# A local-attention stack: folded value and output projections, windows mixed on the input, scores one step ahead

**Trace summary.** The page is one execution under the profiler, slowest core; times in us unless marked ns, Lnnn a source line. Parts: engine busy times, 40 slices in busy tenths (PEclk is TensorE's granted clock), DMA queues, the critical chain, the costliest instruction groups (busy, mean ns, idle before and its releaser), DMA issues.

```text
span 2911.7 us, 98296 instructions
## 1 busy us (share of the span) xinstructions
PE 2789.5 (96%) x40886; PEld 1832.5 (63%) x40886; DVE 2336.3 (80%) x3830; ACT 1746.4 (60%) x2618; POOL 1680.3 (58%) x1454
## 2 busy tenths in 40 slices
PE   8999999999999999899999999999999999999997
PEld 5556565655665655566656666666666666666665
DVE  6777755774677776998968999889998999898884
ACT  4455555555666665556666666666666666666663
POOL 1000002000466665676767888878887888788882
PEclk9999999999999999999999999999999999999999
DMA  3000000000011111243234434333443343333332
GB/s 97 1 1 1 1 1 3 1 1 10 21 45 46 45 46 31 77 129 79 73 103 106 99 86 114 84 93 88 114 95 91 92 118 91 88 89 83 89 85 66
DMA packets 183114, 188.24 MB, mean 65 GB/s; under 512 B 77517, under 2 KB 130515, under 8 KB 181139
## 3 DMA queue, kind: packets, MB, share of 16 engines
q1 hardware_dynamic: 182675, 181.94, 24.8%
HBM read 61.00 MB, written 6.03 MB: 23 GB/s over the span
## 4 chain that ended last, share of the span: by engine, by line
PE 73%; DVE 10%; issue 5%; POOL 5%; SPq 3%; ACT 3%; DMA 1%; DVEq 0%; POOLq 0%; ACTq 0%
PE ps L1348 13%; PE ps L587 13%; PE ps L1356 5%; PE ps L1400 5%; PE ps L1442 4%; PE ps L1363 4%; PE ps L622 4%; PE ps L600 4%; PE ps L1389 2%; PE ps L1456 2%; PE ps L1409 2%; PE ps L534 2%; PE ps L605 2%; PE ps L1457 2%; DVE nmx L695 2%
## 5 line engine op out<-in xcount | busy, mean ns | idle before, releaser
L1348 PE MATMUL ps<-wqkv,xcT 128*128 128x512 f32 x1152 | 553.2, 603 | 4.7 <-DVE area L1886 1.6
L587 PE MATMUL ps<-xnT,qp 128*128 128x512 f32 (+3 forms) x1280 | 527.1, 543 | 17.2 <-ACT prob L814 16.3
L2030 POOL TENSOR_TENSOR ra<-ra,rb 128x1024 f32<-128x1024 f32 x191 | 452.4, 2375 | 121.9 <-DVE rb L1854 121.0
L814 ACT ACTIVATE prob<-ps,ebias,shift 128x1024 f32<-128x1024 f32 (+7 forms) x384 | 360.3, 955 | 124.0 <-DVE ebias L704 60.4
L822 ACT ACTIVATE probT<-ps 128x512 f32<-128x512 f32 (+3 forms) x384 | 207.9, 541 | 353.6 <-PE ps L600 353.5
L587 PEld LDWEIGHTS ps<-xnT,qp 128*128 128x128 f32 x1280 | 231.7, 191 | 273.6 <-issue 228.5
L2049 POOL TENSOR_TENSOR ra<-ra,rn 128x1024 f32<-128x1024 f32 x192 | 362.3, 1908 | 8.9 <-DVE ra L1946 1.2
L695 DVE TENSOR_REDUCE nmx<-ps 128x1 f32<-128x1024 f32 (+7 forms) x256 | 245.8, 987 | 108.3 <-PE ps L587 93.3
L1348 PEld LDWEIGHTS ps<-wqkv,xcT 128*128 128x128 f32 x1152 | 196.7, 190 | 154.3 <-issue 143.5
L1630 ACT ACTIVATE sq<-ps 128x1024 f32<-128x1024 f32 x192 | 195.6, 1019 | 85.6 <-PE ps L1348 85.3
L1852 DVE TENSOR_TENSOR ra<-ps,tab 128x1024 f32<-128x1024 f32 x192 | 233.6, 1217 | 3.7 <-issue 3.1
(11 more groups left out here) (274 smaller groups left out, 5651.9 us busy)
## 6 DMA issues: line engine op xcount, KB each, us to landing
vw<-vs SPq DMA_DIRECT2D x576, 130.0 KB
vw<-vs SPq DMA_DIRECT2D x384, 65.0 KB
bc<-bc_scratch SPq DMA_DIRECT2D x128, 128.0 KB, 2.9
area<-bc_scratch SPq DMA_DIRECT2D x128, 128.0 KB, 4.3
wqkv<-lwqkv_dram SPq DMA_DIRECT2D x6, 1536.0 KB, 8.6
xc<-xs SPq DMA_DIRECT2D x96, 32.0 KB
wo<-lwo_dram SPq DMA_DIRECT2D x6, 512.0 KB, 9.6
xc<-xs SPq DMA_DIRECT2D x96, 31.8 KB
```

The costliest lines, as they stand in the source:

```text
L587: mm = E.matmul(ps[:, 2 * r + o // 512, 0:w], k.qp[:, group % 2, g % NTH * P:(g % NTH + 1) * P], k.xnT[:, k0 + o:k0 + o + w], start=True, ...
L814: A.activation(k.prob[:, r, 0:nk], ps[:, 2 * r:2 * r + 2, :].rearrange("p a b -> p (a b)")[:, 0:nk], ACT.Exp, bias=k.ebias[:, row % 2:row ...
L1348: mm = E.matmul(to[:, c, :], k.xcT[:, n % 4, :], k.wqkv[l % 2][:, at + 512 * c:at + 512 * (c + 1)], start=True, stop=True)
L2030: G.tensor_tensor(k.ra[:, n % 2, w, :], k.ra[:, n % 2, w, :], k.rb[:, w, :], ALU.add).then_inc(s("added_" + what), 1)
```

**Timings so far.**

- median of 3 runs: 2913.63 us
- lowest and highest: 2913.45 and 2914.07 us
- span of the profiled execution: 2911.7 us
- TensorE (PE) busy: 2789.5 us, 96%
- VectorE (DVE) busy: 2336.3 us, 80%
- ScalarE (ACT) busy: 1746.4 us, 60%
- GpSimd (POOL) busy: 1680.3 us, 58%
- share of TensorE in the chain that ended last: 73%

**Computes.**

```python
def attn_layer(x, Wqkv, qs, ksc, Wo):            # x: 2048 x 128, shifted by a token in its second half
    q, k, v = jnp.split(x @ Wqkv, 3, -1)         # each 2048 x 1024, then 16 heads of 64
    q = l2norm(q) * qs; k = l2norm(k) * ksc      # then rotary tables on q and k
    out = local_attention(q, k, v)               # windows of 32: own window and the one before
    return out @ Wo                              # 1024 x 128
...
    sim = jnp.einsum('bhwie,bhwje->bhwij', bq, bk2) * QK_SCALE
    attn = jax.nn.softmax(jnp.where(mask, -jnp.finfo(sim.dtype).max, sim), -1)
    out = jnp.einsum('bhwij,bhwje->bhwie', attn, bv2)
for i in range(6):
    x = attn_layer(shift_tokens(x), ...) + x
    x = ffn_layer(shift_tokens(x), ...) + x
```

**Modification.** Attention is rewritten as sums over the input: with `Wvo = Wv Wo` per head (128 x 128), `out = sum over heads of probs (x Wvo)`. The projection v, its spread by DMA into windows, and the transposes of the probabilities and of the output on TensorE are gone. `fold` computes Wvo per layer; `mix` multiplies the shifted input of each window (32 rows) with the probabilities of all heads; the output projection takes 16 products in place of 8. VectorE no longer writes shifted scores: ScalarE takes the exponential in PSUM with the maximum as its bias, head by head (16 a tile); VectorE sums, weighs and turns the probabilities in 32 x 32 blocks. The rotation is one instruction for each of q and k, and the sum of squares one for both. The scores of tile n + 1 are issued in step n, and the pair table becomes a cycle of four. The bias b2 goes into the down projection as a row of ones, the copies of the scan's states go to ScalarE, and the scan starts one step later.

```diff
-    def turn_probs(n):
-    ...
-    def values(n, o):
-    ...
-    def turn_out(n):
-    ...
+    def fold(place, n, l, half):
+        to = pair((place, n), ("folded", 2 * l + half + 1))
+        E.wait_ge(s("wvo"), 32 * (l + 1))
+        for j in range(4):
+            for o in range(2):
+                at = slice(o * DH, (o + 1) * DH)
+                mm = E.matmul(to[:, o, j * P:(j + 1) * P], k.wvT[at, 4 * half + j, :], k.wo[at, 4 * half + j, :], start=True, stop=True, skip_group_check=True)
+        mm.then_inc(s("fold_mm"), 1)
+
+    def mix(n):
+        to = [pair((f"mix{i}", n), ("mixT", 2 * n + i + 1)) for i in range(2)]
+        E.wait_ge(s("prT"), n + 1)
+        E.wait_ge(s(f"xp{n % PRING}"), 32 * (n // PRING + 1) - (0 if n % PRING else 16))
+        prT = k.prT[:].rearrange("p (c a q) -> p c a q", a=2, q=WIN)
+        for half in range(2):
             for w in range(4):
+                at = slice(WIN * w, WIN * (w + 1))
+                of = k.xc[at, n % XRING, :] if half == 0 else k.xp[at, n % PRING, :]
+                mm = E.matmul(to[w // 2][:, w % 2, :], of, prT[at, :, 1 - half, :], start=half == 0, stop=half == 1, skip_group_check=True)
...
-            for c in range(8):
-                mm = E.matmul(to[:, 0, 0:P], k.oT[:, c * P:(c + 1) * P], k.wo[:, l % 2, c, :], start=c == 0, stop=c == 7, skip_group_check=True)
+            for c in range(H):
+                mm = E.matmul(to[:, 0, 0:P], k.mixT[:, c, :, :].rearrange("p w q -> p (w q)"), k.wvo[:, l % 2, c, :], start=c == 0, stop=c == H - 1, skip_group_check=True)
```

ScalarE and VectorE:

```diff
+    def probs(n, o):
+        of = pair("scores", n)[:, o, :]
+        A.wait_ge(s("top_s"), n + 1)
+        for j in range(8):
+            here = of[:, j * DH:(j + 1) * DH]
+            ins = A.activation(here, here, ACT.Exp, bias=k.nmxl[:, n % 2, 8 * o + j:8 * o + j + 1])
+        ins.then_inc(s("exp"), 1)
+
+    def mix_out(n, i):
+        A.wait_ge(s("mixed"), 2 * n + i + 1)
...
+        A.activation(k.mixT[:, :, 2 * i:2 * i + 2, :].rearrange("p c w q -> p w c q"), pair(f"mix{i}", n).rearrange("p w (c q) -> p w c q", q=WIN), ACT.Copy).then_inc(s("mixT"), 1)
...
+    def weigh(n):
+        V.wait_ge(s("exp"), 2 * n + 2)
+        V.tensor_reduce(k.suml[:], heads("scores", n), X_AXIS, ALU.add).then_inc(s("v"), k.v.up())
+        V.wait_ge(s("v"), k.v.n)
+        V.reciprocal(k.recl[:], k.suml[:]).then_inc(s("v"), k.v.up())
+        V.wait_ge(s("v"), k.v.n)
+        V.tensor_tensor(k.pr[:].rearrange("p (h d) -> p h d", d=DH), heads("scores", n), bcast(k.recl[:], 2, DH), ALU.mult).then_inc(s("weighed"), 1)
+        V.wait_ge(s("weighed"), n + 1)
...
+        V.transpose(k.prT[:], k.pr[:]).then_inc(s("prT"), 1)
...
-        V.tensor_tensor(out_a, of, bcast(tab[:, 2 * w, :], 1, H), ALU.mult)
-        V.tensor_tensor(out_b[:, :, 0:32], of[:, :, 32:64], bcast(tab[:, 2 * w + 1, 0:32], 1, H), ALU.mult)
-        V.tensor_tensor(out_b[:, :, 32:64], of[:, :, 0:32], bcast(tab[:, 2 * w + 1, 32:64], 1, H), ALU.mult).then_inc(s("rotated_" + what), 1)
...
+        V.tensor_tensor(k.rot[:, n % 2, w, :, :].rearrange("p c (h d) -> p c h d", d=DH), bcast(heads(what, n), 1, 2),
+                        bcast(k.tab[:, n % FRAME, 2 * w:2 * w + 2, :], 2, H), ALU.mult).then_inc(s("rotated_" + what), 1)
```

More of the change, by code:

```diff
@@ L44 @@
 SCANS = 9060
-VALUE_HEADS = [2 * (2 * c + i) + o for i in range(2) for o in range(2) for c in range(4)]
-OUT_HEADS = [2 * (2 * c + i) + o for o in range(2) for i in range(2) for c in range(4)]
+XRING, PRING = 8, 4
 class Count:
@@ L1104 @@
 LAST_FOUR = NTILE // 4 - 1
-FIRST_UNIT = 22
+FIRST_UNIT = 23
 CHUNK_STEPS = NS + 2
@@ L1137, in pair_table @@
 def pair_table():
-    table = {("side", -3): 3, ("side", -2): 2, ("q", 0): 0, ("k", 0): 1, ("v", 0): 3, ("turn_sa", 0): 2, ("out", 0): 0, ("side", -1): 3, ("q", 1): 1,
-             ("k", 1): 2, ("rows_q", 0): 0, ("rows_k", 0): 3, ("down_last", 0): 1}
+    table = {("side", -3): 3, ("side", -2): 2, ("q", 0): 0, ("k", 0): 1, ("turn_sa", 0): 2, ("out", 0): 0, ("side", -1): 3, ("q", 1): 1, ("k", 1): 2,
+             ("rows_q", 0): 0, ("rows_k", 0): 3, ("scores", 0): 1}
+    x, y, z, w = 0, 3, 2, 1
     for n in range(LAST_STEP):
-        a, b, c, d = (3, 1, 2, 0) if n % 2 else (0, 1, 2, 3)
-        table.update({("scores", n): a, ("q", n + 2): b, ("side", n): c, ("k", n + 2): d, ("turn_probs", n): a, ("v", n + 1): c, ("values0", n): b,
-                      ("extra", n): a, ("late", n): a, ("values1", n): c, ("rows_q", n + 1): d, ("rows_k", n + 1): b, ("turn_out", n): c})
-    return table
+        table.update({("q", n + 2): x, ("k", n + 2): y, ("side", n): z, ("rows_q", n + 1): x, ("rows_k", n + 1): y, ("late", n): z, ("extra", n): z,
+                      ("scores", n + 1): x, ("mix0", n): w, ("mix1", n): y})
+        if n == NTILE + 4:
+            table["down_last", 0] = w
+        x, y, z, w = z, w, y, x
+    return table
+FOLDS = {0: (("late", 0, 0), ("extra", 0, 1))}
+FOLDS.update({NT * (l - 1) + 8 + half: (("late", l, half),) for l in range(1, L) for half in range(2)})
 def forward_step(n):
@@ L1224, in fetch_four, with keys_before @@
         S.dma_start(k.xf[0:1, a:b, DH:P], k.ys[P - 1:P, t + a:t + b, DH:P]).then_inc(s("xf"), 16)
[L1226 to L1237, removed]
+    def keys_before(n):
+        b = n % PRING
+        S.wait_ge(s(f"xc{n % 2}"), 48 * (n // 2 + 1))
+        if n >= PRING:
+            S.wait_ge(s("mixed"), 2 * (n - PRING + 1))
+        if n:
+            S.dma_start(k.xp[0:WIN, b, :], k.xc[P - WIN:P, (n - 1) % XRING, :]).then_inc(s(f"xp{n % PRING}"), 16)
+        S.dma_start(k.xp[WIN:P, b, :], k.xc[0:P - WIN, n % XRING, :]).then_inc(s(f"xp{n % PRING}"), 16)
     def load_chunk(c):
@@ L1298, in transformer_sp @@
             load_forward(n // NT + 1)
+        if n + 2 < NTILE:
+            keys_before(n + 2)
         if n + 4 < NTILE:
@@ new lines, in mix @@
+    def mix(n):
[4 more added lines that the diff above has]
+        for half in range(2):
+            for w in range(4):
+                at = slice(WIN * w, WIN * (w + 1))
+                of = k.xc[at, n % XRING, :] if half == 0 else k.xp[at, n % PRING, :]
+                mm = E.matmul(to[w // 2][:, w % 2, :], of, prT[at, :, 1 - half, :], start=half == 0, stop=half == 1, skip_group_check=True)
+                if half == 1 and w % 2 == 1:
+                    mm.then_inc(s("mixed"), 1)
@@ L1438, in side @@
             l = (n - 1) // NT
-            E.wait_ge(s("oT"), n)
-            E.wait_ge(s(f"wqkv{l % 2}"), 32 * (l // 2 + 1))
-            for c in range(8):
-                mm = E.matmul(to[:, 0, 0:P], k.oT[:, c * P:(c + 1) * P], k.wo[:, l % 2, c, :], start=c == 0, stop=c == 7, skip_group_check=True)
+            E.wait_ge(s("mixT"), 2 * n)
+            E.wait_ge(s("folded"), 2 * l + 2)
+            for c in range(H):
+                mm = E.matmul(to[:, 0, 0:P], k.mixT[:, c, :, :].rearrange("p w q -> p (w q)"), k.wvo[:, l % 2, c, :], start=c == 0, stop=c == H - 1, skip_group_check=True)
             mm.then_inc(s("fin_mm"), 1)
@@ L1461, in down @@
         for t in range(4):
-            for j, (o, w) in enumerate(FCH):
+            for j, w in enumerate(FROWS):
                 mm = E.matmul(to[:, 0, t * P:(t + 1) * P], k.hv[0:w, j, t * P:(t + 1) * P], k.w2[0:w, m // (NT // 4) % 2, j, :], start=j == 0, stop=j == 2,
@@ L1564, in transformer_pe @@
     turn_rows("k", 0)
+    scores_first(0)
+    scores_second(0)
     for n in range(LAST_STEP):
-        if n < NTILE:
-            scores_first(n)
         if n + 2 < NTILE:
             project_q(n + 2)
-        if n < NTILE:
-            scores_second(n)
+            project_k(n + 2)
         if n <= NTILE:
             side(n)
[L1574 to L1589, removed]
         if n + 1 < NTILE:
@@ L1599, in transformer_pe @@
             rates(n, RATE_STEPS[n])
+        for place, l, half in FOLDS.get(n, ()):
+            fold(place, n, l, half)
+        forward(n)
+        if n == HAT_STEP:
+            turn_hat()
+        if n in IN_EXTRA:
+            project_in("extra", n, IN_EXTRA[n])
+        if n + 1 < NTILE:
+            scores_first(n + 1)
         if n < NTILE:
-            turn_out(n)
-        if n == NTILE - 1:
-            forward(n)
+            mix(n)
+        if n + 1 < NTILE:
+            scores_second(n + 1)
 def transformer_act(k):
@@ L1638, in turned_input, with folded @@
         A.activation(k.xcT[:, n % 4, :], pair("side", n - 3)[:, 1, 0:P], ACT.Copy).then_inc(s("xcT"), 1)
[L1640 to L1647, removed]
+    def folded(place, n, l, half):
+        A.wait_ge(s("fold_mm"), 2 * l + half + 1)
+        if l >= 2:
+            A.wait_ge(s("fin_mm"), NT * (l - 1))
+        to = k.wvo[:, l % 2, :, :].rearrange("p (o j) n -> p o j n", o=2)[:, :, 4 * half:4 * half + 4, :]
+        A.activation(to, pair(place, n).rearrange("p o (j n) -> p o j n", n=P), ACT.Copy).then_inc(s("folded"), 1)
     def queries_out(n):
@@ L1758, in transformer_act @@
     for n in range(LAST_STEP):
```

(158 more changed lines are left out.)

212 lines of the change are left out of this document (65 added, 147 removed).

**Predicted.** The prediction took TensorE to bound the layers at 17.65 us a tile. With 16.4 us after the change, 96 tiles by 1.2 us gave 115 us, less about 10, so 105 us off: 2808 us, between 2730 and 2900.

**After the run.** The edit saved 3.6% of the run time.

| kernel | median, us | against the kernel before, 95% interval |
|---|---|---|
| before | 2913.85 | 1 |
| changed | 2807.93 | 0.9635 (0.9621 to 0.9648) |

The change takes off 105.9 us, 3.6%. The forecast was 2808 us.

The account below looks back on a forecast made before the run.

Parts of the forecast that it names:

- TensorE bounds the layers: Late stretch of the old kernel: TensorE busy 98% at full granted clock, ahead of VectorE 91%, GpSimd 84%, ScalarE 66%.
- the chain that goes round all engines once a step: Changed step: mix, copy, projection, square, exponentials, weighing, mix passes all engines, none with much room; 16.4 us a tile taken.
- TensorE falls by 2.0 us a tile to 15.5: TensorE per tile: 5.8 us removed, 1.93 added in the output projection and 1.9 in mixing.
- The windows' products overlap: Mixing on TensorE: sixteen 32-row passes at 0.48 us each, four windows side by side, 1.9 us a tile.
- VectorE falls from 16.0 to 15.2 us: VectorE per tile: merged rotations save about 0.3 us, about 4.4 of softmax work becomes about 3.9, states move off.
- ScalarE rises to about 14, GpSimd stays near 15: Per tile: ScalarE gains sixteen short exponentials and two copies of 1.04 us, from 11.6 us; GpSimd stays near 15.
- 16.4 us a tile, and 10 us for folding and the convolution's steps: Whole kernel: 96 tiles by 1.2 us saved is 115 us, less about 10, 105 us in all.
- The other side: no overlap, mixing at 7.7 us, 3280 us: Mixing: 32-row products do not overlap, TensorE rises 3.8 us a tile; chance 0.15 of slower by over 0.2%.

**Why the prediction was right on the time, and wrong in one step.**

**The main cause of the measured outcome.** The step of the old kernel had two limits of nearly the same length: TensorE's work, 17.3 of 17.65 us, and a loop from TensorE through VectorE's list and back, since scores, softmax, values and output of a tile all stood in one step. The loop shows by what lengthens it: with seven of eight output products left out on TensorE, and the other branch's scan moved from ahead of VectorE's maximum to behind its shift of the scores, the old kernel took 3043.13 us, 143 us more than with the products left out alone. The change takes TensorE to 15.4 us and the step to 16.2 us in the same stretch. That it shortens the loop too is inferred: the old kernel with only TensorE relieved kept its step of 17.7 us. Neither alone gives the gain. With eight of the new output products done twice, which puts TensorE back at its old load, the changed kernel took 2937.07 us, slower than the 2913 us before the change. With seven of eight output products left out of the old kernel, and nothing else touched, it took 2899.67 us, 11 us below the old kernel of the same comparison, of the change's 106 us; with 14 transposes behind the values left out instead, 2879.75 us, 31 us below. Each of these two takes about as much from TensorE as the whole change does.

**"TensorE bounds the layers"** (98% busy). This is the step that failed: half true. Busy 98% it was, but of 1.7 us a tile taken off it in the output projection, 1.5 came back as a longer wait for the same tile's softmax. A busy share near 100% did not say that removing work pays. That adding work costs was measured on the changed kernel only. My reading is that the sum came out right since the change also reorders the steps. The prediction treated the chain that goes round all engines once a step as a risk, and not its shortening as a condition of the gain.

**TensorE falls by 2.0 us a tile to 15.5.** Measured 15.4. The terms add up to 15.3 (17.3 less 2.0). The removed parts were priced from rows; the mixing was put at 1.9 us and took 2.2.

**The windows' products overlap.** Right: 0.137 us a pass against 0.46 on the full array, 3.4 times. The Trainium skill, "TensorE: Matmul & The Clock Gate", "Why this matters for your kernels", gives 3.07 times for four tiles of 32 rows and 512 columns; the measured 3.4 is somewhat more.

**VectorE falls from 16.0 to 15.2 us.** Measured 15.3 over the late stretch (564.9 us busy in 37 tiles). The merged rotations saved 0.7 us a tile and not 0.3. That the amount matters less than its size is new: with the shift given back to VectorE (1.23 us a tile more) and 2.3 us a tile taken from ScalarE by the same edit, the kernel took 2837.62 us, 30 us more.

**ScalarE rises to about 14, GpSimd stays near 15.** Measured 13.7 and 15.1. Right.

**16.4 us a tile, and 10 us for folding and the convolution's steps.** Measured 16.2 in the late stretch and 16.58 over all steps, 110.4 us between the first maximum and the last, and 3.3 us given back in the tail. The 10 us are of the size of the 9.6 us that steps 16 to 23 lost, whose cause is open. The 16.4 was an allowance above TensorE's 15.5 and not worked out from the loop, and 1.25 us a tile would have made 120 us where the sum took 115. So that 2808 came so close to the measured 2807.93 us is in part luck.

**The other side: no overlap, mixing at 7.7 us, 3280 us.** The mechanism exists, and its price was right as far as it went. With all mixing forced into one band of 32 rows the kernel took 3737.47 us. At full granted clock sixteen such passes make 7.4 us (0.46 each). What the price left out is that the granted clock then fell, to 0.75 to 0.79 over that stage, which lengthened the second half of the passes and the projections behind them: a step took 26.3 us where the changed kernel takes 16.6.

**What holds the changed kernel.** Not TensorE's work at the output projection: with half of it left out the kernel took 2811.36 us, and 1.2 of the 1.8 us a tile saved came back as a wait for the rotated and scaled q and k. It is the pattern of the old kernel again, with another wait. With 1.8 us a tile less on GpSimd it took 2779.09 us, 29 us less, where 1.8 us over 96 tiles are 173 us, and VectorE's scans beside it got shorter. So the load of one engine doesn't set this step, and the path that does was not followed further.

**What stays open.** The second limit of the old kernel was shown by what lengthens it (the scan moved behind the shift: 143 us more) and by waits that did not move. Which part of the new step removes it, the scores one step ahead, the four-pair cycle, the lighter softmax on VectorE, or the scan at the end of VectorE's list, was not run alone. The transfers that spread v into windows, gone as well, were hardly waited for: 1.0 us in 600 ahead of the values in the old kernel.

**What to carry to other kernels.**

When an engine is nearly full and the work of one item runs through several engines within one step, look where the work to be removed stands. Here work that stood between an item's product and the wait for that product's return turned into a wait when it was removed: 1.7 us a tile over 96 tiles are 163 us, and the kernel got 11 us faster. Take the item's stages apart over two steps in the same change, and check both directions: a little work less and a little work more on the full engine, at more than one place of its list.

In VectorE's list, what stood between two things that TensorE waited for was paid nearly in full (1.9 of 2.5 us a step). Long work that nobody waits for in this step is best tried behind the last of them.

**What the runs showed of the hardware.**

The granted clock fell to 0.75 to 0.79 of full (a mix of the levels 2.4 and 1.2 GHz) in a stretch where TensorE was busy 97% to 99% of the time (1900 to 2300 us), in the kernel whose mixing passes all used one band of 32 rows. The changed kernel, whose passes spread over four bands, kept 1.00 with TensorE busy 95%. The fall came within a run of sixteen such passes, without idle time: the granted clock was 1.00 over the first of them, then 0.74, then 0.50, the level of 1.2 GHz; a pass took 0.46 us at full clock and 0.88 in the second half of the run. The Trainium skill, "TensorE: Matmul & The Clock Gate", "What's actually happening", says that the default is the throttled state and that activity releases it; this run shows that a TensorE busy by its records can still lose the clock.

VectorE's clamp of 32 elements a partition took 620 ns on average in the changed kernel, 394 with GpSimd relieved and 356 with TensorE loaded more (GpSimd 85% busy), while its long reduction beside it took 2243 to 2244 ns in all three. The Trainium skill, "SBUF — State Buffer", "Who interferes with whom", says that `tensor_scalar` can contend with GpSimd for a shared pair of ports and that `tensor_reduce` never does on trn2; the traces agree with both.
